# Keys of the last three units before their values, denominators before the sum, and a layer that begins with two 256-token tiles

**Profiler page.** One profiled execution on the slowest core, in us unless ns is written; L12 is line 12 of the kernel. 1 busy time (PEld: TensorE's weight loads), 2 busy tenths in 40 slices (PEclk: granted clock), 3 DMA queues, 4 the chain that ended last, 5 costly groups with the idle time before them and its releaser, 6 DMA issues. The chain is left out here.

```text
span 1517.6 us, 23923 instructions; the slowest of 8 cores (1509.5 to 1517.6 us)
## 1 busy us (share of the span) xinstructions
PE 1387.5 (91%) x7339; PEld 1172.8 (77%) x7339; DVE 948.5 (63%) x1801; ACT 916.2 (60%) x1524; POOL 705.3 (46%) x539
## 2 busy tenths in 40 slices
PE   6897899999997999999987999998969799998897
PEld 6776788888876788888776788887768798776697
DVE  5557688763666788753667778745562577667431
ACT  1685566666885665665885556657735676746221
POOL 2542455645533456555424565555524485323521
PEclk9998999999998999999999999999989899998899
DMA  7110000000020000000110000000040243220000
GB/s 217 49 61 10 1 1 1 1 1 1 22 63 1 1 1 2 1 1 1 53 32 1 1 1 1 1 0 8 22 137 1 65 147 116 99 112 5 1 1 15
DMA packets 16082, 47.59 MB, mean 31 GB/s; under 512 B 1220, under 2 KB 7244, under 8 KB 13144
## 3 DMA queue, kind: packets, MB, share of 16 engines
q1 hardware_dynamic: 15960, 46.07, 10.0%
HBM read 45.52 MB, written 0.55 MB: 30 GB/s over the span
## 5 line engine op out<-in xcount | busy, mean ns | idle before, releaser
L595 POOL TENSOR_TENSOR h_l<-hf,h_h 128x512 fp32r<-128x512 f32 (+2 forms) x232 | 281.0, 1220 | 218.9 <-ACT h_h L750 218.4
L121 PE MATMUL ps<-x_h,whi 128*128 128x512 f32 (+2 forms) x824 | 309.9, 381 | 13.5 <-ACT h_h L750 4.5
L747 ACT ACTIVATE hf<-ps,prm 128x512 f32<-128x512 f32 (+2 forms) x232 | 148.2, 639 | 279.1 <-PE ps L126 199.5
L122 PE MATMUL ps<-x_h,wlo 128*128 128x512 f32 (+2 forms) x824 | 300.4, 369 | 0.0
L126 PE MATMUL ps<-x_l,whi 128*128 128x512 f32 (+2 forms) x824 | 240.5, 373 | 25.3 <-DVE x_l L1043 19.4
L126 PEld LDWEIGHTS ps<-x_l,whi 128*128 128x128 f32 x824 | 149.5, 191 | 58.1 <-issue 31.9
L121 PEld LDWEIGHTS ps<-x_h,whi 128*128 128x128 f32 x824 | 157.2, 191 | 47.8 <-issue 22.9
L122 PEld LDWEIGHTS ps<-x_h,wlo 128*128 128x128 f32 x824 | 157.4, 191 | 23.3
L887 PE MATMUL ps<-h_h,whi 128*128 128x512 f32 (+2 forms) x464 | 170.1, 371 | 0.0
L888 PE MATMUL ps<-h_h,wlo 128*128 128x512 f32 (+2 forms) x464 | 168.5, 368 | 0.0
L1017 DVE RECIPROCAL V<-V 128x512 f32<-128x512 f32 (+2 forms) x50 | 146.1, 2921 | 5.2
(11 more groups left out here) (333 smaller groups left out, 3043.3 us busy)
## 6 DMA issues: line engine op xcount, KB each, us to landing
xcur<-in_wmoe SPq DMA_DIRECT2D x9, 1024.0 KB, 6.1
stage_b<-in_wl SPq DMA_DIRECT2D x16, 320.0 KB, 3.0
wide<-in_wmoe SPq DMA_DIRECT2D x5, 1024.0 KB, 5.0
xt<-in_x SPq DMA_DIRECT2D x8, 512.0 KB, 7.2
stage_b<-in_wl SPq DMA_DIRECT2D x16, 256.0 KB, 2.7
xcur<-in_wf SPq DMA_DIRECT2D x4, 1024.0 KB, 7.4
wide<-in_wmod SPq DMA_DIRECT2D x2, 1536.0 KB, 14.4
stage_a<-in_wl SPq DMA_DIRECT2D x4, 768.0 KB, 5.6
```

What stands on the lines that cost most here:

```text
L121: pe.matmul(out, wh, mh, start=start and i == 0, stop=False)
L122: pe.matmul(out, wl, mh, start=False, stop=False)
L595: pool.tensor_tensor(h_l[:, n % R_HH, 0:w], hf[:, n % R_HF, 0:w], h_h[:, n % R_HH, 0:w].bitcast(F32), ALU.subtract).then_inc(s["h_l_s"], 1)
L747: act.activation(hf[:, n % R_HF, 0:w], ps[:, n % R_BANK, 0:w], ACT.Gelu_apprx_tanh, bias=vec(L, "b1", n))
```

**Timings so far.**

- three timed runs: 1518.05, 1519.17, 1607.93 us; median 1519.17
- profiled execution: span 1517.6 us (cores 1509.5 to 1517.6)
- PE busy: 1387.5 us, 91%
- DVE, ACT, POOL busy: 948.5 (63%), 916.2 (60%), 705.3 (46%) us
- mean granted TensorE clock: 0.968
- layer 0, 60 to 118 us (projection): PE busy 56.52 of 58 us, ACT 47.98
- layer 0, 118 to 170 us (late queries, prologue, turn 0): PE busy 40.00 of 52 us
- consecutive matmuls of 512 columns, layer 0: start at 105.97, 106.19, 106.43, 106.66 us
- consecutive matmuls of 256 columns, layer 0: start at 122.70, 122.82, 122.94, 123.05 us

**Task.**

```python
q = x @ Wq[i] + bq[i]; k = x @ Wk[i] + bk[i]; v = x @ Wv[i] + bv[i]
Q = elu(q) + 1.0;  K = elu(k) + 1.0
KV = einsum('nsh,nsh->nh', K, v);  Ksum = sum(K, axis=1)     # over all tokens
Z = 1.0 / (Q * Ksum[:, None, :] + 1e-06)
V = Q * KV[:, None, :] * Z
a = gelu(gelu(V @ Wo[i] + bo[i]))
x = ln(a + x, ln1_s[i], ln1_b[i])
h = gelu(x @ W1[i] + b1[i]);  f = gelu(h @ W2[i] + b2[i])
x = ln(f + x, ln2_s[i], ln2_b[i])
```

**Modification.** In each layer the last three units (`AHEAD`) now have their three keys projected first, then their three values, then, in layers 0 to 2, their three queries. Their K is held in `hf`, `ga` and `f2`. The sum of keys is reduced by itself as soon as the keys are in, and the denominators and reciprocals of tile 0 are computed between the value sums (`inverse`), so that behind the sum of values only the `quotient` is left. In layers 0 to 2 the tiles are now 256, 256 and seven of 512. Tile 1 goes through the attention part in the prologue, in banks and buffers of its own (6, `f2`). The dummy transposes of the prologue go from 38 to 18 in layers 0 to 2; in layer 3 the first group goes from 40 to 30. The steps of turns 0 to 2 are moved accordingly.

```diff
-TILES = ((0, T // 2),) + tuple((t * T - T // 2, T) for t in range(1, NT)) + ((N - T // 2, T // 2),)
+TILES = ((0, T // 2), (T // 2, T // 2)) + tuple((t * T, T) for t in range(1, NT))
...
+        AHEAD = tuple(range(NL - 3, NL))
...
-        PRODUCTS = [[(kind, u) for u in range(NL) for kind in ("kvq" if u in beside(L) else "kv")] + [("q", u) for u in fill(L)] for L in range(LAYERS)]
-        ELUS = [("%s" % kind, g_of(L, u)) for L in range(LAYERS) for kind, u in PRODUCTS[L] if kind != "v"]
+        def after_keys(L):
+            a, b, c = AHEAD
+            values = [("v", a, 6), ("v", b, 2), ("v", c, 4)]
+            return [("v", a, 6), ("v", b, 4), ("v", c, 0), ("q", a, 2), ("q", b, 6), ("q", c, 0)] if fill(L) else values
+        PRODUCTS = [[(kind, u) for u in range(AHEAD[0]) for kind in ("kvq" if u in beside(L) else "kv")] + [("k", u) for u in AHEAD]
+                    + [(kind, u) for kind, u, _ in after_keys(L)] for L in range(LAYERS)]
+        ELUS = [("%s" % kind, g_of(L, u)) for L in range(LAYERS) for kind, u in PRODUCTS[L] if kind == "q" or (kind == "k" and u not in AHEAD)]
         def bank_of(L, kind, u):
-            if kind == "q" and u in fill(L):
-                return (6, 0, 2)[u - fill(L).start]
-            return (4, 0, 2)[PRODUCTS[L].index((kind, u)) % 3]
+            late = [bank for k, v, bank in after_keys(L) if (k, v) == (kind, u)]
+            return late[0] if late else (4, 0, 2)[PRODUCTS[L].index((kind, u)) % 3]
...
+            if kind == "k" and u in AHEAD:
+                return (hf, ga, f2)[AHEAD.index(u)], None
...
+        def attention_room(L, t):
+            if second_is_early(L) and t == 1:
+                return 6, f2, yn_b, m.stats_b, m.mv_b, m.veps_b, m.rstd_b
+            return 4, ga, yn_a, m.stats_a, m.mv_a, m.veps_a, m.rstd_a
+        def attention_steps(L, j):
+            if not second_is_early(L):
+                return {(1, "product"): 1, (3, "tokens"): 1, (7, "channels"): 1} if j == 0 else {}
+            if j == 0:
+                return {(2, "channels"): 1, (9, "product"): 2}
+            if j == 1:
+                return {(3, "tokens"): 2, (8, "channels"): 2}
+            if j + 1 == NL or j == END:
+                return {}
+            at = (2, 5, 7) if j == 2 else (0, 4, 6)
+            return {(n, step): j + 1 for n, step in zip(at, ("product", "tokens", "channels"))}
...
-            steps = {0: [(2, 0, 3)], 1: [(2, 1, 1), (3, 0, 5), (3, 1, 7)]}.get(j, [(j + 2, 0, 3), (j + 2, 1, 7)])
+            steps = {0: [(2, 0, 1), (2, 1, 5)], 1: [(3, 0, 7)], 2: [(3, 1, 1), (4, 0, 5), (4, 1, 7)]}.get(j, [(j + 2, 0, 3), (j + 2, 1, 7)])
...
+                if u == END:
+                    for t in range(AHEAD[0], PARTS):
+                        rest_of_weights(L, t)
+                    for v in fill(L)[:2]:
+                        queries(L, v)
...
             def prologue(L):
-                late = fill(L)
-                if late:
-                    queries(L, late[0])
-                    negatives(L, "q", late[1])
-                    exponentials(L, "q", late[1])
+                late = fill(L)[2:]
                 v_high(L, 0, 0)
                 v_high(L, 0, 1)
-                if late:
-                    negatives(L, "q", late[2])
-                    exponentials(L, "q", late[2])
+                for u in late:
+                    negatives(L, "q", u)
+                    exponentials(L, "q", u)
                 gelu_table()
                 gelus_a(L, 0)
-                if late:
-                    positives(L, late[1])
-                    positives(L, late[2])
-                evac_norm_a(L, 0)
-                v_high(L, 1, 0)
-                v_high(L, 1, 1)
+                if second_is_early(L):
+                    v_high(L, 1, 0)
+                    v_high(L, 1, 1)
+                    for u in late:
+                        positives(L, u)
+                    gelus_a(L, 1)
+                    evac_norm_a(L, 0)
+                else:
+                    evac_norm_a(L, 0)
+                    v_high(L, 1, 0)
+                    v_high(L, 1, 1)
...
-                product_of(L, "v", u)
+                if u not in AHEAD:
+                    product_of(L, "v", u)
                 if u in beside(L):
                     product_of(L, "q", u)
                 if L and u == 0:
                     tokens_b(L - 1, END)
+                if u == END:
+                    for kind, v, _ in after_keys(L):
+                        product_of(L, kind, v)
...
             def prologue(L):
-                for u in fill(L):
-                    product_of(L, "q", u)
                 pe.wait_ge(s["low_s"], PARTS * (L + 1))
-                pe.wait_ge(s["tot_s"], L + 1)
-                if fill(L):
-                    pe.wait_ge(*read_of(L, "q", fill(L)[0]))
-                else:
-                    pe.wait_ge(s["evac_b"], g_of(L, 0))
-                    keep_busy(pe, ps, 6, ident, 40)
+                if second_is_early(L):
+                    product_a(L, 0)
+                    pe.wait_ge(*read_of(L, "q", fill(L)[1]))
+                    keep_busy(pe, ps, 6, ident, 9)
+                    tokens_a(L, 0)
+                    product_a(L, 1)
+                    keep_busy(pe, ps, 5, ident, 9)
+                    channels_a(L, 0)
+                    tokens_a(L, 1)
+                    return
+                pe.wait_ge(*read_of(L, "v", AHEAD[0]))
+                keep_busy(pe, ps, 6, ident, 30)
                 product_a(L, 0)
                 keep_busy(pe, ps, 6, ident, 9)
                 tokens_a(L, 0)
...
+            def project_ahead(L):
+                a, b, c = AHEAD
+                high(L, c)
+                key_sum(L, a)
+                key_sum(L, b)
+                if not fill(L):
+                    value_sum(L, a)
+                key_sum(L, c)
+                dve.wait_ge(s["kk_s"], g_of(L, c) + 1)
+                dve.tensor_reduce(tot[:, 0:KC], acc[:, 0:KC], AX.X, ALU.add).then_inc(s["ksum_s"], 1)
+                inverse(L, 0, 0)
+                value_sum(L, a if fill(L) else b)
+                inverse(L, 0, 1)
+                if fill(L):
+                    value_sum(L, b)
+                value_sum(L, c)
+                dve.wait_ge(s["kv_done"], g_of(L, c) + 1)
+                dve.tensor_reduce(tot[:, KC:2 * KC], acc[:, KC:2 * KC], AX.X, ALU.add).then_inc(s["tot_s"], 1)
+            def inverse(L, v, c):
+                a, w = tiles(L)[v]
+                h, out = KC * g_of(L, v), room_of_v(v)[:, c, 0:w]
+                if c == 0:
+                    dve.wait_ge(s["ksum_s"], L + 1)
+                    dve.wait_ge(s["q_done"], g_of(L, v) + 1)
+                if v != 1:
+                    wait(dve, s["v_l_s"], KC * value_before(L, v) + (c + 1 if v else 0))
+                dve.tensor_scalar(out, Q[:, c, a:a + w], tot[:, c:c + 1], 1e-6, ALU.mult, ALU.add).then_inc(s["den_s"], 1)
+                dve.wait_ge(s["den_s"], h + c + 1)
+                dve.reciprocal(out, out).then_inc(s["rec_s"], 1)
...
             def prologue(L):
-                value(L, 0, 0)
-                value(L, 0, 1)
+                quotient(L, 0, 0)
+                quotient(L, 0, 1)
                 value(L, 1, 0)
+                if not second_is_early(L):
+                    sum_a(L, 0)
+                    measure_a(L, 0)
+                    norm_a(L, 0)
+                    value(L, 1, 1)
+                    rest_a(L, 0)
+                    return
+                value(L, 1, 1)
                 sum_a(L, 0)
                 measure_a(L, 0)
-                denominator(L, 1, 1)
                 norm_a(L, 0)
-                quotient(L, 1, 1)
+                sum_a(L, 1)
+                measure_a(L, 1)
                 rest_a(L, 0)
+                norm_a(L, 1)
             def turn(L, j):
                 v, attn, ffn, norm = parts(L, j)
+                if not second_is_early(L):
+                    if j == 0:
+                        sum_a(L, 1)
+                        measure_a(L, 1)
+                        norm_a(L, 1)
+                        rest_a(L, 1)
+                    else:
+                        sum_b(L, norm)
+                        measure_b(L, norm)
+                        norm_b(L, norm)
+                    return
                 if j == 0:
-                    if v is not None:
-                        value(L, v, 0)
-                    sum_a(L, attn)
-                    measure_a(L, attn)
-                    norm_a(L, attn)
-                    rest_a(L, attn)
+                    value(L, 2, 0)
+                    value(L, 2, 1)
+                    rest_a(L, 1)
                     return
                 sum_b(L, norm)
-                if j == 1 and attn is not None:
-                    value(L, attn, 1)
-                if v is not None and j > 1:
+                if j == 1:
+                    sum_a(L, 2)
+                    measure_b(L, 0)
+                    measure_a(L, 2)
```

(137 more changed lines are left out.)

35 lines of the change are left out of this document (22 added, 13 removed).

**Effect.** The kernel now needs 1.7% more time.

The changed kernel takes 1543.65 us (median of 5 runs) against 1519.17 us before, a ratio of 1.0166 with a 95% interval of 1.015 to 1.0181. It is 1.7% slower; 1506 us was predicted, with a range that ended at 1519. Timed again on two more chips the ratio was 1.0176 (1.0154 to 1.0198) and 1.018 (1.014 to 1.022). In some executions some of the cores show a lower granted clock and the kernel takes longer; the ratios leave these out, and where every execution had such cores, the others are compared.

The account below looks back on a forecast made before the run. TensorE was taken to bound the layers; gains of about 4 us in each of layers 0 to 2 and 3 in layer 3 gave 1519 - 15 = 1504 us, put at 1506 for a longer lower-clock stretch, range 1495 to 1519.

Parts of the forecast that it names:

- The new stall: At unit 7's keys: the remaining keys no longer cover the split, another 2.8 us; about 1 us for it in layer 3.
- The wait of 1.93 us ahead of tile 0's output product: Layer 0, before tile 0's output product: with reciprocals and denominators off the chain behind the sum, only this 1.93 us is winnable.
- Interleaving tiles 0 and 1: Second chain, output product to feed-forward's low operand: about 15 us, 1.5 us shorter plus 1.5 us of tile 1's product included.
- The narrow tile 1, and V of tile 2 formed in turn 0: Turns 0 to 2: tile 1 at 256 columns and early V remove about half the waits, 2 to 3 us.
- Layer 3 was to gain 4 us: Layer 3, without late queries: the reciprocals were bare, so 4 us less, minus about 1 us for the same stall.
- The strongest way to the other side: Split stalls and crowded VectorE in turn 1 cost 3 us a layer more, lower clock lasts 3 us longer: about 1523 us.

**Why the prediction was wrong.**

The main cause of the slowdown is a stall in the projection, in each of the four layers. With the keys of units 6, 7 and 8 one behind the other, TensorE reaches unit 7 before its operand is cast and split, stands 2.39 and 0.79 us in layer 1 (1.17 us before), and then works at half clock. With buffers of its own for that operand, which let VectorE cast it one unit earlier, and nothing else changed, the kernel took 1529.49 us where the changed one took 1543.71 and the one before 1519.74: 14.2 of 24.0 us. The remaining 10 us are about the price of the new tile widths, which alone made the kernel before 0.44% slower on one chip and about 10 us slower on another.

- **The new stall was put at 2.8 us in layers 0 to 2, about 1 us in layer 3.** This is the step that failed most: its mechanism was right and its idle time about right, but the clock was put at nothing in this term. TensorE's waits at the keys of unit 7 grew by 2.9, 2.0 and 2.9 us in layers 0 to 2, and by 2.5 us in layer 3, where there had been none. From unit 6's keys to tile 0's output product the changed kernel took 5.1, 4.4, 4.9 and 1.5 us longer than the kernel before with the new widths alone, although in layers 0 to 2 it waits less for V at the end. In these layers most of the difference is what the pause does to the clock: granted 0.54 and 0.50 in the 6 us behind it in layer 1, so that matmuls of 512 columns start every 0.43 us and not every 0.23. With 14 dummy transposes in the pause those behind it ran at the higher level again. And with unit 7's own buffers two cores of one execution had the same two waits at unit 8's keys in layer 1 (0.6 and 1.3 us); the one whose clock fell to 0.59 took 31.1 us for this stretch, the one whose clock stayed at 1.00 took 29.6.
- **The wait of 1.93 us ahead of tile 0's output product was to vanish.** This failed too. In layer 1 it went from 2.04 to 1.16 us, with 0.47 against 0.30 us for the low part behind it. About 0.7 us was won, not 1.9; with unit 7's own buffers the two waits were 1.56 and 0.44 us on one core. The reciprocals did leave the chain, but ScalarE still has the late queries ahead of its cast of V. In layer 1 of the changed kernel V is ready at 468.5, and the cast begins 1.9 us later:

```profile
467.64 0.88 DVE L1127 SCALAR_TENSOR_TENSOR V<-wide,tot,V 128x256 f32<-128x256 f32 x2 [0.17 <-DVE tot L1106]
...
469.26 1.25 ACT L726 ACTIVATE wide<-ps,prm 128x512 f32<-128x512 f32 x2
470.40 0.72 ACT L764 ACTIVATE v_h<-V 128x256 fp32r<-128x256 f32 x2
```

- **Interleaving tiles 0 and 1 was to take about 15 us from the output product to the feed-forward's low operand, tile 1's output product included, for a gain of 3 us.** The figure held: in layer 1 it went from 16.66 us (458.36 to 475.02) to 14.63 us (471.52 to 486.15). The reason was another. With the new widths alone, and no interleaving, it was 13.34 us (462.73 to 476.07; 13.3 to 14.7 over the cores), since the reciprocals for a tile 1 of 256 columns are half as long; tile 1's output product, about 1.5 us, came behind it. So the narrow tile shortened the chain, and interleaving added next to nothing in this stretch.
- **The narrow tile 1, and V of tile 2 formed in turn 0, were to take 2 to 3 us out of the waits of turns 0 to 2.** This step failed by its sign. Without the first wait for tile 0's low operand, which belongs to the chain above, TensorE's waits in these turns of layer 1 rose from 4.9 to 9.8 us. The longest in the changed kernel are these (waiter, releaser, us, times, longest):

```profile
PE ps L121 <- ACT h_h L824: 4.4, 4, 1.6
PE ps L126 <- DVE x_l L1154: 3.3, 2, 1.9
PE ps L121 <- ACT v_h L764: 2.6, 1, 2.6
```

VectorE has as much to do for V of tiles 2 and 3 as before (two reciprocals of 3.35 us a tile), and a turn of 256 columns covers half as much of it. ScalarE takes its work in order, so its cast of V stands between two hidden gelus and holds the second back. In the changed kernel, layer 1:

```profile
492.18 0.63 ACT L764 ACTIVATE v_h<-V 128x512 fp32r<-128x512 f32 x1 [3.83 <-DVE V L1127]
...
493.69 0.36 PE L121 MATMUL ps<-x_h,whi 128*128 128x256 f32 x1 [1.62 <-ACT h_h L824]
```

The new widths put alone into the kernel before show it too. They cost 0.44% (0.27 to 0.61%) on one chip, and about 10 us on another by the cores with a mean clock of 0.96 or more. In that kernel turn 1, half as wide, still lasted 29.6 us against 33.1 in layer 1, though its 96 feed-forward matmuls can start every 0.12 and not every 0.23 us, which alone is 11 us less; its wait for V of tile 2 was 4.03 us against 2.56.
- **The start of the next layer was not in the sum at all.** Two units of 256 columns stand there now. In layer 1 TensorE waited 0.82 and 1.97 us for VectorE's key sums at the keys of units 1 and 2, against 1.14 us at unit 1's before.
- **Layer 3 was to gain 4 us, as its reciprocals stood bare.** This failed. Reciprocals and value sums run on one engine. Timeline of VectorE in layer 3 of the changed kernel:

```profile
1127.62 0.17 DVE L1098 TENSOR_REDUCE tot<-acc 128x2 f32<-128x18 f32 x1
...
1128.53 2.15 DVE L1119 RECIPROCAL V<-V 128x320 f32<-128x320 f32 x1
1130.60 0.65 DVE L1052 SCALAR_TENSOR_TENSOR ga<-ps,prm,ga 128x512 f32<-128x512 f32 x1
...
1132.33 2.15 DVE L1119 RECIPROCAL V<-V 128x320 f32<-128x320 f32 x1
1134.40 0.32 DVE L1052 SCALAR_TENSOR_TENSOR f<-ps,prm,f 128x192 f32<-128x192 f32 x1
...
1135.17 0.17 DVE L1106 TENSOR_REDUCE tot<-acc 128x2 f32<-128x18 f32 x1
```

TensorE has its last values product at 1129.4 and then its filler. The two reciprocals stand ahead of the last two value sums, one before each, so the total comes at 1135.2 and TensorE waits 4.60 us for V. The work went from behind the sum to ahead of it and stayed on the path. With unit 7's own buffers, layer 3 took 23.8 us from unit 6's keys to tile 0's output product, against 24.2 before: 0.4 us won, not 4. From there to the feed-forward's low operand it grew from 17.43 to 18.28 us in the changed kernel.

The strongest way to the other side was put at 1523 us, by the split, a crowded VectorE and the lower clock. All three are what happened. The pause itself was about as long as counted; the clock behind it and the waits for VectorE were counted too low. What is left with unit 7's own buffers, 1529.49 against 1519.74 us, is about what the widths cost alone, and on another chip the two kernels stood at 1.004 and 1.0044 of the kernel before. That the rest of the reordering is worth nearly nothing is worked out from these, not shown by a run of its own. The kernel with the buffers and the old widths can't show it: it was as slow as the changed one (1.0173). Up to tile 0's output product it took about as long as the kernel before, but from there to the low operand 20.77 us in layer 1 against 16.66, with a tile 1 twice as wide in the new prologue.

**What to carry to other kernels.**

When products are reordered so that a short one stands where two stood, look at what the ones behind it wait for: an operand chain over three engines that was just covered turns into a pause, and the pause is paid again in clock. Moving work ahead of a sum shortens the path only if it leaves the engine that forms the sum, or fits a gap of that engine, and if the next engine on the path is free when the result comes. Narrow tiles at the head of a stage cover less of the work of fixed width that other engines do for the tiles behind them.

**What the runs showed of the hardware.**

A small VectorE operation took longer beside GpSimd's work. In each of layers 0 to 2 of the changed kernel the first denominator took 1.42, 1.36 and 1.35 us while the second took 0.35, as the first did before. In layer 1:

```profile
458.01 1.36 DVE L1117 TENSOR_SCALAR V<-wide,tot 128x256 f32<-128x256 f32 x1 [0.24 <-DVE tot L1098]
...
456.68 2.55 POOL L607 TENSOR_TENSOR wlo<-stage_b,whi 128x512 fp32r<-128x512 f32 x2 [8.38 <-ACT whi L741]
```

It ends at 459.37, just behind GpSimd's two splits (459.23), which the change moved into that place. The Trainium skill, "SBUF — State Buffer", section "SBUF: two separate sides", says that GpSimd operations and some kinds of VectorE operations take a shared pair of ports by an exclusive lock, held for a whole instruction. The trace agrees in its times; no run took the splits away.

Chips differ by 1% for the same kernel: the kernel before took 1517.88, 1519.17 and 1519.74 us in three of the comparisons and 1534.06 us in the fourth. Unit 7's own buffers stood at 1.004 there and at 1.0076 on another chip.
